# Low parts of the weights checked on TensorE, and the upper diagonal zeroed by GpSimd

## The edit

The maxima on VectorE and GpSimd's gathering are taken out. In their place TensorE multiplies each block of 128 columns of the feed-forward weights' low parts by itself, and all products add up in one PSUM tile; VectorE takes its diagonal, one matmul with a matrix of -1 sums that over the partitions, and VectorE turns the sum into the flag. In TensorE's order `known` now stands ahead of the first feed-forward step. The four tiles of x are loaded ahead of the first weights, and the statistics of batch 1's x stand later in VectorE's order. The mask matmuls of the transposed scores are gone; instead GpSimd writes zeros above the diagonal of the exponentials, between the exponential and `p_hi`. The small steps of the normalisation on GpSimd take two tiles at a time. The written orders of all engines are new; all down steps of a batch now stand ahead of the end of its own attention.

```diff
-LOADS = ("x0", "x1", "q0", "k0", "x2", "x3", "rope", "v0", "v1", "scales", "p1", "g0", "p2", "g1", "g2", "p3", "g3", "g4", "g5",
-         "g6", "g7", "d5", "g8", "g9", "g10", "d0", "d1", "d2", "d3", "d4", "o0", "o1")
+LOADS = ("x0", "x1", "x2", "x3", "q0", "k0", "rope", "v0", "v1", "p1", "g0", "p2", "g1", "g2", "p3", "scales", "g3", "g4", "g5",
+         "g6", "g7", "g8", "g9", "g10", "d5", "d0", "d1", "d2", "d3", "d4", "o0", "o1")
...
-    turn_x:0.0 turn_x:0.1 turn_x:0.2 turn_x:0.3 project_qk:0.0.0 project_qk:0.0.1 project_v:0.0 project_v:0.1
...
-    project_qk:1.0.1 scores_t:0.3.2 down1:0.0 down0:0.1 values:0.3.0 values:0.3.1 values:0.3.2 down1:0.1 known
+    turn_x:0.0 turn_x:0.1 turn_x:0.2 turn_x:0.3 project_qk:0.0.0 project_qk:0.0.1 w_check:g0 project_v:0.0
+    project_v:0.1 project_v:0.2 project_v:0.3 scores:0.0.0 w_check:g1 project_qk:0.1.0 scores:0.0.1 w_check:g3
+    w_check:d5 w_check:g4 w_check:g2 w_check:g5 scores:0.0.2 w_check:g6 turn_max:0.0 scores_t:0.0.0 w_check:g7
+    w_check:g8 scores_t:0.0.1 project_qk:0.1.1 w_check:g9 scores_t:0.0.2 w_check:g10 values:0.0.0 w_check:d0
+    values:0.0.1 w_check:d1 scores:0.1.0 values:0.0.2 w_check:d2 scores:0.1.1 w_check:d3 scores:0.1.2 w_check:d4
+    turn_flag turn_max:0.1 known scores_t:0.1.0 gate:0.0 up:0.0 scores_t:0.1.1 project_qk:0.2.0 gate:0.1
+    scores_t:0.1.2 up:0.1 project_qk:0.2.1 gate:0.2 up:0.2 values:0.1.0 values:0.1.1 values:0.1.2 gate:0.3 up:0.3
+    scores:0.2.0 gate:0.4 up:0.4 scores:0.2.1 gate:0.5 up:0.5 scores:0.2.2 gate:0.6 up:0.6 turn_max:0.2 gate:0.7
+    scores_t:0.2.0 up:0.7 project_qk:0.3.0 scores_t:0.2.1 project_qk:0.3.1 scores_t:0.2.2 gate:0.8 up:0.8
...
-    turn_max:0.0 project_qk:0.1.1 scores_t:0.0.0 down0:-1.2 down1:-1.2 scores_t:0.0.1 down0:-1.3 scores_t:0.0.2
-    values:0.0.0 down1:-1.3 scores:0.1.0 values:0.0.1 values:0.0.2 out:-1.0 scores:0.1.1 out:-1.1 out:-1.2
...
-    project_qk:1.0.1 scores_t:0.3.2 down1:0.0 down0:0.1 values:0.3.0 values:0.3.1 values:0.3.2 down1:0.1
...
+    turn_max:0.0 project_qk:0.1.1 scores_t:0.0.0 out:-1.0 scores_t:0.0.1 out:-1.1 scores_t:0.0.2 out:-1.2 out:-1.3
...
+    project_qk:1.0.1 scores_t:0.3.2 down1:0.2 down0:0.3 values:0.3.0 values:0.3.1 values:0.3.2 down1:0.3
...
-    x_stats:0.0 x_stats:0.1 w_lo:q0 x_lo:0.0 w_lo:k0 x_stats:0.2 x_stats:0.3 x_lo:0.1 x_lo:0.2 x_lo:0.3 x_stats:1.0
-    x_stats:1.1 w_lo:v0 rope_cos:0.0.0 rope_swap:0.0.0 scales rope_cos:0.0.1 w_lo:v1 rope_swap:0.0.1 w_lo:p1 w_lo:g0
...
+    x_stats:0.0 x_stats:0.1 x_stats:0.2 x_stats:0.3 w_lo:q0 w_lo:k0 x_lo:0.0 w_lo:v0 x_lo:0.1 x_lo:0.2 w_lo:v1
+    x_lo:0.3 w_lo:p1 rope_cos:0.0.0 w_lo:g0 rope_swap:0.0.0 rope_cos:0.0.1 w_lo:p2 scales rope_swap:0.0.1 w_lo:g1
+    v_lo:0.0 w_lo:g2 v_lo:0.1 w_lo:p3 v_lo:0.2 w_lo:d5 w_lo:g3 max:0.0.0 w_lo:g4 rope_cos:0.1.0 rope_swap:0.1.0
+    w_lo:g5 max:0.0.1 w_lo:g6 max:0.0.2 split_max:0.0 w_lo:g7 x_stats:1.0 x_stats:1.1 w_lo:g8 v_lo:0.3 w_lo:g9
+    p_lo:0.0.0 w_lo:g10 rope_cos:0.1.1 rope_swap:0.1.1 w_lo:d0 p_lo:0.0.1 w_lo:d1 p_lo:0.0.2 w_lo:d2 max:0.1.0
+    w_lo:d3 max:0.1.1 w_lo:d4 max:0.1.2 lo_diag split_max:0.1 flag w_lo:o0 norm:0.0 w_lo:o1 times_gate:0.0
+    times_up:0.0 p_lo:0.1.0 rope_cos:0.2.0 rope_swap:0.2.0 row times_gate:0.1 times_up:0.1 p_lo:0.1.1 rope_cos:0.2.1
+    rope_swap:0.2.1 p_lo:0.1.2 times_gate:0.2 times_up:0.2 norm:0.1 times_gate:0.3 times_up:0.3 max:0.2.0
+    times_gate:0.4 times_up:0.4 max:0.2.1 times_gate:0.5 times_up:0.5 max:0.2.2 split_max:0.2 times_gate:0.6
...
-    normalise:0.0 w_hi:q0 x_hi:0.0 normalise:0.1 w_hi:k0 x_hi:0.1 normalise:0.2 normalise:0.3 x_hi:0.2 x_hi:0.3
-    w_hi:v0 normalise:1.0 normalise:1.1 w_hi:v1 w_hi:p1 qk_hi:0.0.0 w_hi:g0 v_hi:0.0 qk_hi:0.0.1 w_hi:p2 v_hi:0.1
...
+    w_hi:q0 normalise:0.0 normalise:0.1 w_hi:k0 x_hi:0.0 normalise:0.2 w_hi:v0 normalise:0.3 x_hi:0.1 x_hi:0.2
+    w_hi:v1 x_hi:0.3 w_hi:p1 w_hi:g0 w_hi:p2 w_hi:g1 qk_hi:0.0.0 v_hi:0.0 w_hi:g2 v_hi:0.1 w_hi:p3 qk_hi:0.0.1
+    exp:0.1.1 tanh:0.1 p_hi:0.1.1 exp:0.1.2 qk_hi:0.2.0 h_hi:0.1 p_hi:0.1.2 tanh:0.2 h_hi:0.2 qk_hi:0.2.1 tanh:0.3
...
                     for h in range(GH):
                         rows = slice(h * HD, (h + 1) * HD)
-                        nc.tensor.matmul(ps_s[:, h, at:at + width], minus[rows, :],
-                                         mT[rows, j:TILES, :].rearrange("p i q -> p (i q)"), start=False,
-                                         stop=width > P, skip_group_check=True)
-
-                for h in range(GH):
-                    for _, at in T_ROUNDS[r]:
-                        last = nc.tensor.matmul(ps_s[:, h, at:at + P], mask[:, :], ident_b[:, :], start=False, stop=True,
+                        last = nc.tensor.matmul(ps_s[:, h, at:at + width], minus[rows, :],
+                                                mT[rows, j:TILES, :].rearrange("p i q -> p (i q)"), start=False, stop=True,
                                                 skip_group_check=True)
                 last.then_inc(t_scored, 1)
 
...
+            def w_check(name):
+                if name == "d5":
+                    pe.wait_ge(w_last_lo, 1)
+                else:
+                    pe.wait_ge(w_lo, NUMBER[name] + 1)
+
+                lo = weight(name, LO)
+                for k in range(dict(PIECES)[name] // P):
+                    last = nc.tensor.matmul(ps_f[0][:, 0:P], lo[:, k * P:(k + 1) * P], lo[:, k * P:(k + 1) * P],
+                                            start=(name == first_checked and k == 0), stop=False, skip_group_check=True)
+                last.then_inc(lo_checked, 1)
+
+            def turn_flag():
+                pe.wait_ge(lo_diagonal, 1)
+                nc.tensor.matmul(ps_f[1][0:HD, 0:P], minus[:, 0:HD], lo_squares, start=True, stop=True).then_inc(lo_turned, 1)
...
-                if b == 0:
-                    pe.wait_ge(w_lo, NUMBER[f"g{c}"] + 1)
...
-                    if b == 0 and t == 0:
-                        pe.wait_ge(w_lo, NUMBER["d4"] + 1)
-                        pe.wait_ge(w_last_lo, 1)
...
-            def w_max(name):
-                if name == "d5":
-                    dve.wait_ge(w_last_lo, 1)
-                else:
-                    dve.wait_ge(w_lo, NUMBER[name] + 1)
-                n = INNER_PIECES.index(name)
-                nc.vector.tensor_reduce(lo_max[:, n:n + 1], weight(name, LO), AX.X, ALU.max,
-                                        apply_absolute_value=True).then_inc(lo_maxed, 1)
-
-            def max_of_all():
-                n = len(INNER_PIECES)
-                dve.wait_ge(lo_maxed, n)
-                nc.vector.tensor_reduce(lo_max[:, n:n + 1], lo_max[:, 0:n], AX.X, ALU.max).then_inc(lo_maxed, 1)
-                dve.wait_ge(lo_maxed, n + 1)
-                nc.vector.tensor_scalar(lo_any[:, 0:1], lo_max[:, n:n + 1], 0.0, None,
-                                        ALU.is_gt).then_inc(lo_maxed, 1)
+            def lo_diag():
+                dve.wait_ge(lo_checked, len(INNER_PIECES))
+                nc.vector.tensor_tensor(lo_squares, ps_f[0][:, 0:P], ident[:, :], ALU.mult).then_inc(lo_diagonal, 1)
 
             def flag():
-                dve.wait_ge(lo_gathered, 1)
-                nc.vector.tensor_copy(lo_flag[:, :], lo_any[:, 1:2]).then_inc(lo_known, 1)
+                dve.wait_ge(lo_turned, 1)
+                dve.wait_ge(table_loaded, 1)
+                nc.vector.tensor_reduce(lo_any[0:HD, 0:1], ps_f[1][0:HD, 0:P], AX.X, ALU.min).then_inc(lo_small, 1)
+                dve.wait_ge(lo_small, 1)
+                nc.vector.tensor_scalar(lo_any[0:HD, 1:2], lo_any[0:HD, 0:1], 0.0, None, ALU.is_lt).then_inc(lo_small, 1)
+                dve.wait_ge(lo_small, 2)
+                nc.vector.tensor_copy(lo_flag[0:HD, :], lo_any[0:HD, 1:2]).then_inc(lo_known, 1)
 
...
+                if a == 0:
+                    dve.wait_ge(lo_turned, 1)
...
             def split_p(a, r):
-                act.wait_ge(exp_done, 3 * a + r + 1)
+                act.wait_ge(p_masked, 3 * a + r + 1)
                 nc.scalar.activation(p_hi_s[r][:, :, :], probs[r][:, :, :], ACT.Copy).then_inc(p_hi, 1)
...
+            nc.scalar.activation(lo_any[:, 0:1], p_shift[:, :], ACT.Tanh).then_inc(table_loaded, 1)
...
-            def rstd_of(b, t):
-                at = b * TILES + t
-                pool.wait_ge(var_done, at + 1)
-                pool.wait_ge(x_normed, max(at - 3, 0))
-                nc.gpsimd.tensor_scalar(rstd[:, t, 0:1], mean_var[:, t, 1:2], EPS, X_SCALE ** -2, ALU.add,
+            def rstd_of(b, u):
+                at, pair = 2 * b + u, slice(2 * u, 2 * u + 2)
+                pool.wait_ge(var_done, 2 * (at + 1))
+                pool.wait_ge(x_normed, max(2 * (at - 1), 0))
+                nc.gpsimd.tensor_scalar(rstd[:, pair, 0:1], mean_var[:, pair, 1:2], EPS, X_SCALE ** -2, ALU.add,
                                         ALU.mult).then_inc(rstd_done, 1)
-                pool.wait_ge(rstd_done, 3 * at + 1)
```

(117 more changed lines are left out.)

73 lines of the change are left out of this document (20 added, 53 removed).

## What the kernel has to compute

```python
xn = _layernorm(x, axis=-1)
# attention: 16 heads of 32, q and k rotated by position, causal mask
scores = jnp.einsum('bhqd,bhkd->bhqk', q, k) / math.sqrt(D_HEAD) + mask
out = jnp.einsum('bhqk,bhkd->bhqd', _softmax(scores), v)
# feed-forward part: weights drawn from {-1, 0, 1}, 1408 inner columns
g = jnp.einsum('th,ih->ti', xf, gate_w) * gate_s
u = jnp.einsum('th,ih->ti', xf, up_w) * up_s
ffn = jnp.einsum('ti,hi->th', jax.nn.silu(g) * u, down_w) * down_s
x = x + out @ WO.T + ffn
```

## Where the time went without the edit

| | before |
|---|---|
| median of 3 runs | 1237.49 us (1235.34 to 1237.67) |
| profiled execution, its own time | 1236.96 us |
| its span in the trace | 1235.2 us |
| TensorE busy (matmul) | 1169.1 us, 95% |
| VectorE, ScalarE, GpSimd busy | 853.3, 577.1, 554.7 us |

### Profiler output for the unedited kernel

The page is one execution under the profiler, slowest core; times in us unless marked ns, Lnnn a source line. Parts: engine busy times, 40 slices in busy tenths (PEclk is TensorE's granted clock), DMA queues, the critical chain, the costliest instruction groups (busy, mean ns, idle before and its releaser), DMA issues.

```text
span 1235.2 us, 28989 instructions
## 1 busy us (share of the span) xinstructions
PE 1169.1 (95%) x12718; PEld 576.1 (47%) x12718; DVE 853.3 (69%) x1217; ACT 577.1 (47%) x619; POOL 554.7 (45%) x456
## 2 busy tenths in 40 slices
...
GB/s 365 120 2 1 2 35 28 10 44 1 36 19 27 27 1 40 14 53 2 19 36 18 35 2 36 18 36 19 10 35 14 48 2 19 19 19 35 2 1 69
DMA packets 18273, 40.72 MB, mean 33 GB/s; under 512 B 2272, under 2 KB 2272, under 8 KB 18144
## 3 DMA queue, kind: packets, MB, share of 16 engines
...
## 4 chain that ended last, share of the span: by engine, by line
PE 75%; POOL 9%; issue 6%; DVE 3%; ACT 2%; SPq 2%; DMA 2%; POOLq 0%; ACTq 0%; DVEq 0%
PE ps_f L541 12%; PE ps_f L553 11%; PE ps_a L423 10%; PE ps_f L570 7%; PE ps_f L587 7%; PE ps_a L440 6%; PE ps_s L458 5%; PE ps_s L486 4%; PE ps_a L515 4%; POOL x_sin L920 3%; PE ps_s L463 3%; PE ps_s L497 2%; PE ps_a L522 2%; POOL x_cos L925 2%; DMA x_in<-x_dram 2%
## 5 line engine op out<-in xcount | busy, mean ns | idle before, releaser
L727 DVE TENSOR_TENSOR probs<-probs,p_hi 128x2048 f16<-128x2048 f32 (+1 forms) x96 | 195.6, 2046 | 76.7 <-ACT p_hi L855 76.0
L714 DVE TENSOR_REDUCE top<-ps_s 128x4 f32<-128x2048 f32 (+3 forms) x128 | 187.6, 1486 | 38.0 <-PE ps_s L463 37.0
L850 ACT ACTIVATE probs<-ps_s,smalls 128x2048 f32<-128x2048 f32 (+1 forms) x96 | 161.3, 1680 | 101.3 <-PE ps_s L497 101.3
L920 POOL TENSOR_TENSOR x_sin<-x_sin,rope_s 128x512 f32<-128x512 f32 x64 | 120.1, 1877 | 184.7 <-DVE x_sin L704 184.7
L942 POOL TENSOR_TENSOR hT<-inner,hT 128x512 f16<-128x512 f32 x88 | 131.4, 1493 | 130.1 <-ACT hT L875 128.8
L423 PE MATMUL ps_a<-xT,w_all 128*128 128x512 f16 x768 | 177.1, 382 | 2.4 <-DVE xT L687 1.4
L541 PE MATMUL ps_f<-xT,w_all 128*128 128x512 f16 x748 | 176.1, 379 | 0.4 <-DVE inner L744 0.4
L553 PE MATMUL ps_f<-xT,w_all 128*128 128x512 f16 x748 | 175.9, 379 | 0.1
L855 ACT ACTIVATE p_hi<-probs 128x2048 f16<-128x2048 f32 (+1 forms) x96 | 156.0, 1625 | 2.2
L570 PE MATMUL ps_f<-w_all,hT 128*128 128x512 f16 x660 | 151.7, 379 | 0.5 <-POOL hT L942 0.5
L423 PEld LDWEIGHTS ps_a<-xT,w_all 128*128 128x128 f16 x768 | 73.6, 99 | 83.7 <-issue 3.8
...
## 6 DMA issues: line engine op xcount, KB each, us to landing
...
```

The costliest lines, as they stand in the source:

```text
L714: last = nc.vector.tensor_reduce(top[:, i, :], ps_s[:, :, at:at + (i + 1) * P], AX.X, ALU.max)
L727: nc.vector.tensor_tensor(p_lo_s[r], probs[r][:, :, :], p_hi_s[r][:, :, :], ALU.subtract).then_inc(p_lo, 1)
L850: nc.scalar.activation(probs[r][:, :, :], ps_s[:, :, 0:T_WIDTH[r]], ACT.Exp, bias=p_shift[:, :], scale=SCORE).then_inc(exp_done, 1)
L920: nc.gpsimd.tensor_tensor(x_sin[:, :], x_sin[:, :], rope_s[:, 1, :], ALU.mult).then_inc(qk_sin, 1)
```

## Timing with the edit

Faster: a run takes 2.7% less time than it did.

| | before | after |
|---|---|---|
| median | 1237.58 us | 1204.09 us |
| span of the profiled execution | 1235.2 us | 1202.6 us |
| TensorE busy (matmul) | 1169.1 us | 1130.7 us |
| VectorE, ScalarE, GpSimd busy | 853.3, 577.1, 554.7 us | 837.2, 573.9, 632.0 us |

The ratio after to before is 0.9733, 95% interval 0.9716 to 0.9751. The kernel is 33.5 us faster, where 63.5 us had been forecast.

A forecast was written before the change was run, and what follows sets the result against it. TensorE was taken to bound the kernel: masks -45.2, third terms -25.9 and checks +11.7 sum to -59.4 us; with -4 us net for first batch and end, 1237.5 us becomes 1174 us, between 1158 and 1194.

The forecast's parts named there:

- 512 mask matmuls out: Transposed scores on TensorE: losing 512 mask matmuls of 128 columns saves 45.2 us.
- 128 selects in: GpSimd, from exponential to values: 128 selects, at most 1.2 us each, 150 us in all, find room.
- 110 third-term matmuls out of batch 0: First batch's feed-forward part: 88 gate and up and 22 down matmuls fewer, at 0.235 us, saving 25.9 us.
- 132 check matmuls (+11.7), first batch and end (-4): TensorE's flag check adds 11.7 us; small losses at the end and gains where the old first batch stalled net -4 us.
- Work taken off TensorE comes off the time nearly in full: Between 300 and 450 us TensorE is busy 148.3 of 150 us, so work removed there shortens the time nearly in full.
- Added GpSimd work should find room: Between 300 and 450 us GpSimd is busy only 74.6 of 150 us, so added work there should fit.
- the risk: TensorE's other work covers only half the selects: 75 us come back, about 1249 us; chance of slower 0.04.
- The beginning: Before the feed-forward part: flag near 95 us, TensorE idle near 40 us before it, about nothing gained beyond the sum.
- VectorE's wait of 22 us for batch 1's x: At the beginning, VectorE stands 22 us for x queued behind every weight; the new order takes that wait away.
- The end: A few microseconds may be lost where no down matmuls are left to cover the last attention output.

The follow-up runs named there:

- another kernel with the same selects: The changed kernel with batch 0's gates, ups and first two tiles' down steps put back to three terms; 1224.46 us.

## Afterwards

### Why the prediction was wrong: busy time is no price, and the selects were not free

The forecast was 63.5 us, the kernel gained 33.5 us. The terms of the forecast beside what the runs gave:

| term | forecast | measured | from |
|---|---|---|---|
| 512 mask matmuls out | -45.2 us | -21.6 us | putting them into the changed kernel without selects |
| 128 selects in | 0 | +13.7 us | taking them out of the changed kernel |
| 110 third-term matmuls out of batch 0 | -25.9 us | -19.6 us | putting them back |
| 132 check matmuls (+11.7), first batch and end (-4) | +7.7 us | -6.0 us | what is left of the difference |
| sum | -63.4 us | -33.5 us | |

**The main cause of the shortfall is the swap of masks for selects.** It was to give 45.2 us and gives 7.9 us, open by 4 to 5 us either way: with the mask matmuls put back and GpSimd's selects taken out, the changed kernel still takes 1212.73 us, 25.6 us less than before. About three quarters of the gain thus come from the rest of the change, most of it, 19.6 us, from the third terms that batch 0 no longer needs. That rest gains nothing in a steady batch, which takes 143.2 us without the swap and 143.3 us before; it gains in the first batches and in the last.

**The masks were priced by busy time (the term that was mis-sized most).** The forecast took 45.2 us of busy time over 512 masks, 88 ns each, and all of it as time won. In the trace of the kernel before four masks are 0.40 us long, but the next matmul starts 0.24 us after the first; by starts one costs 58 ns, all 29.8 us. The last 0.16 us of such a burst count as busy, but the next matmul already runs. So busy time over count, which was taken for what a matmul costs in a row of them, is too much for these short bursts. Matmuls of 512 columns suffer less: 0.235 us by busy time, 0.215 us by starts. Measured in the time, the masks cost 21.6 us in the new order and 22.0 us in the old.

**"Work taken off TensorE comes off the time nearly in full" was only partly right.** TensorE was busy 148.3 of 150 us, but part of that covered the time in which GpSimd and ScalarE made its next operands. With the masks alone left out of the kernel before, the time fell by 22.0 us, not 29.8: in a stretch of 700 us TensorE's waits rose from 7.3 to 13.3 us, most of it for GpSimd's low parts of q and k.

**"Added GpSimd work should find room" failed.** GpSimd has room in the sum, 79.8 busy of 150 us, but a select stands between exponential and values, and in GpSimd's order ahead of low parts for which TensorE waits. With the selects alone taken out the kernel took 1191.12 us, so the 128 selects cost 13.7 us, where the forecast counted nothing. In a steady batch they cost 1.1 us: in five batches TensorE's wait for the low part of the exponentials, 2.6 us, goes without them, and that for q and k falls from 6.6 to 4.7 us. Of the 12.5 us between the two profiled executions 3.9 us fall in the last batch, where the granted clock was lower with selects; another kernel with the same selects kept the clock, so this part is not shown to be theirs. The forecast had named the risk, with half of 150 us exposed; of the 102.3 us that the selects were busy, at most 13.7/102.3 = 13% reached the end.

**The third terms were right in mechanism and a quarter too large.** With the flag known ahead of the first batch's feed-forward part, that part runs two terms instead of three, which was to save 25.9 us; with three terms put back in batch 0 the changed kernel takes 19.6 us more. By starts the 110 matmuls cost 110 x 0.215 = 23.7 us. By batch 1 that kernel is 20.8 us behind, so about 3 us are hidden under waits; in the last 52 us it runs at a higher granted clock, 1.00 against 0.90, and wins some of it back.

**The beginning came out near the forecast, and the first batches behind it better.** The forecast had the flag near 95 us and about 40 us of TensorE's idle time ahead of it, and let the beginning give nothing back. In the trace TensorE starts the last matmul of the flag at 80.9 us. Up to 82 us it is busy for 53.5 us, and so idle for 28.5; behind that it stands at the branch on the flag:

```profile
core 0: us, PE busy (x) PEld busy (x) DVE busy (x) ACT busy (x) POOL busy (x), PEclk, DMA share, GB/s
0.00:82.00 82.00, 53.49 (x573) 29.99 (x573) 64.80 (x78) 46.85 (x53) 33.06 (x43) 0.91 0.47 183
82.00:92.00 10.00, 2.91 (x18) 0.80 (x19) 4.56 (x12) 1.80 (x3) 0.00 (x0) 0.50 0.12 31
92.00:98.00 6.00, 6.00 (x49) 2.42 (x48) 1.44 (x2) 4.39 (x4) 1.79 (x2) 0.72 0.00 0
```

By 98 us it has idled 35.6 us, against 37.0 us in the kernel before, so the beginning gave back little, as forecast. More is won from 98 to 350 us, where TensorE idled 13.1 us before and idles 6.1 us now. First before, then after:

```profile
0.00:98.00 98.00, 61.03 (x524) 28.63 (x528) 57.30 (x77) 38.67 (x45) 32.45 (x48) 0.88 0.40 153
98.00:350.00 252.00, 238.86 (x2547) 117.55 (x2547) 196.00 (x268) 131.01 (x139) 113.96 (x93) 0.98 0.07 19
```

```profile
0.00:98.00 98.00, 62.40 (x638) 33.21 (x639) 70.80 (x91) 53.04 (x58) 34.84 (x45) 0.86 0.41 157
98.00:350.00 252.00, 245.86 (x2628) 118.70 (x2629) 181.36 (x261) 120.69 (x135) 144.63 (x122) 1.00 0.07 22
```

VectorE's wait of 22 us for batch 1's x, queued behind all weights, is gone as forecast: up to 82 us its longest wait for x is 3.5 us. The 11.7 us charged for the check matmuls are again busy time; by starts they are 132 x 58 ns = 7.7 us, and whether TensorE would have waited in part of that time is not shown, as no run leaves them out. At the branch TensorE stands for 7.4 us without a releaser; the granted clock is 0.50, which is 1.2 GHz, in the second window and 0.72 in the third. The branch is not new: the kernel before stood 5.79 us at its own, which the trace puts down to GpSimd's low part of q and k. With the flag neither waited for nor read, the changed kernel takes 5.4 us less.

**The end came as forecast in kind.** With no down matmuls left behind the last attention output, the first matmul of the output projection waits 2.4 us for its low part. That the few microseconds lost there were made up elsewhere is not shown by a run of its own. Nor is the remainder of -6.0 us: it is worked out from three differences from before (-25.6 us with masks in place of selects, -13.9 us with three terms put back, less the -33.5 us of the changed kernel), each uncertain by 2 to 4 us. What it consists of stays open; the trace shows only that TensorE idles 8.4 us less up to 350 us.

Prices by starts alone come close to the kernel without selects, but by luck. Masks 29.8 us and third terms 23.7 us are 53.5 us, less 7.7 us for the checks is 45.8 us and a time near 1192 us; the changed kernel without selects takes 1191.12 us. Yet masks and third terms gave 8.2 and 4.1 us less than that, and the remainder made up for both. What the selects cost, 13.7 us, could not be had from such prices.
